# Local attention of the third layer: outputs made turned, and the inverse sums multiplied into the probabilities by GpSimd

## The chip, the cores and the metric

One NeuronCore of one Trainium2 chip runs the whole four-layer program. The metric is the device time of one execution in microseconds (us). TensorE (PE) multiplies matrices and transposes, VectorE (DVE) and ScalarE (ACT) read PSUM and SBUF, GpSimd (POOL) reads SBUF alone, SyncE (SP) issues DMAs.

## The reference, cut to what matters

The program has four layers of attention and feed-forward. The change is in the "ffn" part of layer L2 (the third), which is itself a small transformer of DEPTH 2 with 8 heads of 64. Its local attention looks at the own window of 64 tokens and the one before:

```python
sim = jnp.einsum('bhwid,bhwjd->bhwij', bq, bk)
sim = jnp.where(mask, -jnp.finfo(sim.dtype).max, sim)
attn = jax.nn.softmax(sim, axis=-1)
out = jnp.einsum('bhwij,bhwjd->bhwid', attn, bv)
...
o = o.transpose(0, 2, 1, 3).reshape(b, n, INNER)
x = x + o @ wo
```

The softmax divides each row of exponentials by its sum. That division can be done to the outputs (64 numbers a row) or to the probabilities (128 numbers a row).

## The kernel before, in words

`layer2` treats 16 batches of 256 tokens (two chunks of 128) one after the other, in software-pipelined rounds: `rounds` runs a few opening rounds, 13 "body" rounds, and closing ones. A round has 24 steps (`ROUND`): 0 to 15 are head pairs of the wide (forgetting) attention, 16 to 19 the four head pairs of the local attention of inner layer 0, 20 to 23 those of inner layer 1. Beside each step the list `BESIDE` puts other work: projections of queries and keys ("qk", l, i), their transposes ("qk_t"), norms, the feed-forward ("up", "down"), output products ("out"), and so on. A round mixes batches: "qk" of inner layer 0 belongs to the next batch ("ahead").

Each engine has its own program, which runs through the same steps in order and waits on semaphores. Nothing overtakes anything on one engine: the order of the calls in `one(rd)` is the order of the queue. PSUM is handed out by rings (`Ring`): A and B of one double bank each, C and G of two banks each. A use of a ring waits (`fill`) until the use before on that bank was read (`took`).

A local pair p at step t went like this:
- step t: TensorE `scores_local` (lines 1799 and 1808, ring A or B); VectorE `maxima` (L2215, the negated row maxima); ScalarE `probabilities_local` (L2102, four exponentials of 128x128 into `probs2`).
- step t+1: TensorE, at the end of its step ahead of the beside items, `turned` (L1862, four transposes of `probs2` into ring C); ScalarE `copies` (L2085) to `probs2T`.
- step t+2: TensorE `weighted` (L1894): `probs2T` is the stationary operand, the values with a column of ones the moving one, so each output row holds 64 outputs and its sum; VectorE `normalised_local` (L2244 reciprocal, L2247 two products) to `on2`.
- once two pairs are there: the item ("o", l, half): TensorE transposes `on2` (L1788), ScalarE copies it to `oT2` (L2151); then ("out", l) multiplies by `wo` (L1992).

Around it: "qk" is a TensorE product (L1969), a square on ScalarE (L2138), five VectorE instructions (L2331 to L2337) and three on GpSimd (L2046 add, L2047 power, L2050 product). VectorE may overwrite `rot` only when GpSimd has added the item before. "wide_k" and "wide_v" (step 19, L1939 to L1949) and "wide_q" (step 20, L1932) make the next batch's wide operands; ScalarE copies wide_k's bank to kT (L2126) and wide_q's in four instructions (L2121). GpSimd also issues two indirect gathers (L893) in steps 6 and 20. SyncE's two DMAs per ("v", l, 1) (`v2_half`) are neither moved nor passed.

## Time and profile before

| | |
|---|---|
| Median of three runs | 2799.08 us (2797.68 to 2801.95) |
| Profiled execution | 2800.63 us, span 2798.8 us |
| PE busy | 2436.5 us (87%) |
| DVE busy | 1936.4 us (69%) |
| ACT busy | 1672.6 us (60%) |
| POOL busy | 929.1 us (33%) |
| Mean granted TensorE clock | 0.945 |

Busy shares are means over layers that have different limits; the third layer takes about 700 to 2140 us of the span. A timeline row gives the start, the length and the idle time of the engine just before it with what ended it; consecutive instructions of one kind are merged (x4). Matmul ends are modelled, so the start of the next instruction says more than an end.

### The profile page before, as it was taken

How to read it: one execution, taken by the hardware profiler on the slowest of the kernel's cores; microseconds unless marked ns; L12 is line 12 of the kernel's file. 1: busy time of each engine (PE TensorE's matmuls, PEld its weight loads, DVE VectorE, ACT ScalarE, POOL GpSimd, SP SyncE). 2: the span in 40 equal slices, each digit the busy share in tenths (PEclk: the TensorE clock that was granted, in tenths of full speed). 3: DMA queues.
4: the chain of work that ended last, by engine and by line, in shares of the span. 5: the costliest groups of instructions: out<-in, count | busy, mean ns of one | idle time of the engine just before them, and what ended most of it. 6: DMA issues, size and time to landing. Idle time of an engine off the chain costs nothing. (4 is left out here: it accounts for less than half of the span.)

```text
span 2798.8 us, 76507 instructions
## 1 busy us (share of the span) xinstructions
PE 2436.5 (87%) x30232; PEld 1817.7 (65%) x30232; DVE 1936.4 (69%) x5802; ACT 1672.6 (60%) x3631; POOL 929.1 (33%) x916
## 2 busy tenths in 40 slices
PE   6858999996889999999999999999997668999975
PEld 6745677774556666666566666666565547998953
DVE  5556544444577777767677767767664498999999
ACT  3334555553445655555655655555553488999997
POOL 3325200003242444334442444334422172111156
PEclk9959999997899999999999999999998689999987
DMA  7201354553000000000000000000000014666611
GB/s 214 39 13 40 109 157 153 151 157 89 11 15 12 17 10 15 12 17 10 17 16 11 17 10 16 11 16 8 14 13 7 1 48 156 203 202 192 202 49 52
DMA packets 104303, 175.16 MB, mean 63 GB/s; under 512 B 16272, under 2 KB 73744, under 8 KB 103824
## 3 DMA queue, kind: packets, MB, share of 16 engines
q1 hardware_dynamic: 94608, 153.20, 18.4%
q0 software_dynamic: 8192, 16.79, 2.1%
q8 instruction: 246, 4.03, 0.6%
q14 instruction: 105, 0.86, 0.1%
q10 hardware_dynamic: 1152, 0.27, 0.0%
HBM read 130.50 MB, written 26.74 MB: 56 GB/s over the span
## 5 line engine op out<-in xcount | busy, mean ns | idle before, releaser
L2046 POOL TENSOR_TENSOR l_qk_raw<-l_qk_raw,l_rot 128x512 f32<-128x512 f32 x128 | 162.0, 1266 | 663.0 <-DVE l_ssm L2337 659.5
L257 PE MATMUL bank<-l_kT,l_qT 32*128 32x128 f32 (+1 forms) x3072 | 357.4, 352 | 8.5 <-DVE l_qm L1382 7.3
L257 PE MATMUL bank<-l_qm,l_kT 32*128 32x128 f32 (+1 forms) x3072 | 353.0, 348 | 0.0
L2078 ACT ACTIVATE l_probsT<-bank 128x768 f32<-128x768 f32 x256 | 207.6, 811 | 225.4 <-PE bank L257 225.2
L276 DVE TENSOR_REDUCE l_tops<-bank 128x2 f32<-128x256 f32 (+1 forms) x384 | 196.9, 513 | 146.7 <-PE bank L257 144.6
L893 POOL DMA_INDIRECT back<-sorted_y,pos x128 | 125.5, 980 | 378.5 <-DMA sorted_y<-l_y_tile 347.3
L2736 DVE RECIPROCAL l_rden<-l_den 128x256 f32<-128x256 f32 x128 | 223.9, 1749 | 18.4 <-ACT l_den L2654 17.3
L277 DVE TENSOR_REDUCE l_tops<-bank 128x2 f32<-128x512 f32 (+1 forms) x384 | 228.0, 594 | 0.0
L257 PEld LDWEIGHTS bank<-l_kT,l_qT 32*128 32x128 f32 x3072 | 207.2, 191 | 17.5 <-DVE l_qm L1382 9.4
L2047 POOL TENSOR_TENSOR l_rinv<-l_ssm,w_neg_half 128x8 f32<-128x8 f32 x128 | 211.7, 1654 | 0.0
L257 PEld LDWEIGHTS bank<-l_qm,l_kT 32*128 32x128 f32 x3072 | 204.6, 189 | 0.0
L245 PEld LDWEIGHTS bank<-masks 32*128 32x128 bf16 x6144 | 77.1, 93 | 187.8 <-DVE l_tops L277 126.3
L1301 ACT ACTIVATE l_probsT<-bank 128x768 f32<-128x768 f32 x128 | 103.7, 810 | 131.8 <-PE bank L257 131.8
L2588 POOL TENSOR_TENSOR l_attnT<-l_q_feat,l_rden 128x256 f32<-128x256 f32 x104 | 76.5, 735 | 312.6 <-DVE l_rden L2736 297.1
L2331 DVE TENSOR_REDUCE l_ss<-l_sq 128x8 f32<-128x512 f32 x128 | 87.5, 684 | 127.8 <-ACT l_sq L2138 127.7
L245 PE MATMUL bank<-masks 32*128 32x64 bf16 x6144 | 129.1, 192 | 51.4 <-DVE l_tops L277 41.4
L2102 ACT ACTIVATE l_probs<-bank,l_negmax 128x128 f32<-128x128 f32 x512 | 146.4, 379 | 41.4 <-DVE l_negmax L2215 41.4
L1969 PE MATMUL bank<-w_qkv,l_hT 128*128 128x512 f32 x256 | 148.6, 665 | 21.4 <-DVE l_rot L2335 17.7
L268 PE MATMUL bank<-l_probsT,l_vs 128*32 128x256 f32 (+1 forms) x3072 | 166.4, 335 | 0.5 <-ACT l_probsT L1301 0.5
L886 POOL DMA_INDIRECT sorted_x<-l_xn,pos x128 | 123.8, 967 | 127.8 <-DVE pos L1023 55.2
L2085 ACT ACTIVATE l_probs2T<-bank 128x512 f32<-128x512 f32 x128 | 77.2, 603 | 131.9 <-PE bank L1862 131.9
L2215 DVE TENSOR_REDUCE l_negmax<-bank 128x4 f32<-128x512 f32 x128 | 88.1, 688 | 83.0 <-PE bank L1808 83.0
(361 smaller groups left out, 6764.8 us busy)
## 6 DMA issues: line engine op xcount, KB each, us to landing
l_expert<-in_experts SPq DMA_DIRECT2D x72, 768.0 KB, 4.2
l_expert<-in_experts SPq DMA_DIRECT2D x72, 578.0 KB, 3.6
l_x_tile<-sorted_x SPq DMA_DIRECT2D x144, 64.0 KB, 4.1
sorted_y<-l_y_tile SPq DMA_DIRECT2D x144, 64.0 KB, 3.8
l_v_half<-l_v SPq DMA_DIRECT2D x32, 264.0 KB, 3.2
sorted_x<-x_all SPq DMA_DIRECT2D x18, 256.0 KB, 4.1
l_v_half<-l_v SPq DMA_DIRECT2D x32, 132.0 KB, 3.2
l_x<-in_x SPq DMA_DIRECT2D x8, 256.0 KB, 5.2
```

Of the source, the lines that this page charges most:

```text
L245: pe.matmul(diagonal(bank)[:, :, m * SLOT:(m + 1) * SLOT], mask[rows, m, :], g.eyes[rows, :, :], start=(m == 0), stop=False, skip_group_ch ...
L257: lasts.append(pe.matmul(bank[:, at:at + n * P], lhs[:, c * P:(c + 1) * P], rhs[:, x0 * P:(x0 + n) * P], start=False, stop=(i == 1), skip_ ...
L268: last = pe.matmul(bank[SLOT * j:SLOT * (j + 1), x0 * P:(x0 + n) * P], vs[:, c, h, :], pt[:, j, at:at + n * P], start=(i == 1), stop=(i == ...
L276: dve.tensor_reduce(tops[:, 0, :], two[:, :, 0:s], AX.X, ALU.max)
L277: return dve.tensor_reduce(tops[:, 1, :], two[:, :, s:AW], AX.X, ALU.max)
L893: pool.indirect_dma_start(q.back[:, c % GB, k, :], None, ybuf, bass.IndirectOffsetOnAxis(q.pos[:, k, c:c + 1], 0)).then_inc(gathered[c % G ...
L1969: G.filled(pe.matmul(b[:, :], hT[l][:, c * P:(c + 1) * P], w["qkv2"][:, l, (i // 2) * INNER:(i // 2 + 1) * INNER], start=True, stop=True), ...
L2046: pool.tensor_tensor(whole, whole, rot[:, :], ALU.add).then_inc(rinv_ready[l], 1)
L2047: pool.tensor_tensor(rinv[l][:, i, :], ssm[l][:, i, :], g.neg_half[:, 0:LH], ALU.pow).then_inc(rinv_ready[l], 1)
L2078: Bt.took(act.activation(probsT[:, (j // 2) % 2, 2 * (j % 2):2 * (j % 2) + 2, :], two[:, :, 0:AW], ACT.Exp), rd, use)
L2102: last = act.activation(probs2[:, p % 2, i, c, :], two[:, i, c * P:(c + 1) * P], ACT.Exp, bias=negmax2[:, p % 2, i, c:c + 1])
L2736: dve.reciprocal(rden[:, n % 3, :], den[:, n % 2, :]).then_inc(rden_ready, 1)
```

## The change

The values lose their column of ones. The row sums come from the sum output (`accum_out`) of the four exponentials on ScalarE. VectorE takes their reciprocals (`invert_local`) as its first work of step t+1, GpSimd multiplies `probs2` by them in place as its first work of step t+1, and TensorE transposes the result as its first work of step t+2 (before: t+1, behind the scores). `weighted` moves to step t+3 and swaps its operands: the values are stationary and `probs2T` moves, so the outputs come out turned (head dimension on the partitions). ScalarE copies them to `oT2` (`outputs_local`), which gets a half per inner layer. The "o" items with their transposes, their ring G uses and their copies are gone; ScalarE's `copies` moves to the head of its step.

```diff
...
     0: [('shift', 0), ('qk_t', 0, 0)],
-    1: [('apply', 0), ('o', 1, 0)],
-    2: [('o', 1, 1), ('normed', 0)],
+    1: [('apply', 0)],
+    2: [('normed', 0)],
     3: [('out', 1)],
...
     20: [('wide_q',)],
-    21: [('o', 0, 0), ('wide_o', 0)],
-    22: [('wide_o', 1), ('o', 0, 1), ('qk', 0, 3)],
+    21: [('wide_o', 0)],
+    22: [('wide_o', 1), ('qk', 0, 3)],
     23: [('out', 0), ('wide_out',)],
...
 AHEAD = ("stats", "norm", "xnT", "gates", "cumulate", "wide_q", "wide_k", "wide_v")
-FIRST = ("qk", "v", "qk_t", "hand", "local", "o", "out")
+FIRST = ("qk", "v", "qk_t", "hand", "local", "out")
 FRONT = ("hT", "qk", "v", "qk_t", "hand")
...
         x, y = ROUND[t - 4], ROUND[t - 5]
+        if w[0] == "local":
+            uses.append((("turned", *w[1:]), wraps(w, 2)))
         if v[0] == "wide" and v[1] % 2 == 1:
...
             uses.append((("sums", y[1] // 2), "wide"))
-        if w[0] == "local":
-            uses.append((w, wraps(w, 2)))
-        if v[0] == "local":
-            uses.append((("turned", *v[1:]), wraps(v, 1)))
+        if a[0] == "local":
+            uses.append((a, wraps(a, 3)))
     if name == "G":
...
         qkT = [sb(f"qkT{l}", [P, 2, IB, S]) for l in range(DEPTH)]
-        v2 = [sb(f"v2_{l}", [P, NC, LH, LV]) for l in range(DEPTH)]
-        v2_half = [sb(f"v2_half{l}", [P, NC, LH, LV]) for l in range(DEPTH)]
+        v2 = [sb(f"v2_{l}", [P, NC, LH, LD]) for l in range(DEPTH)]
+        v2_half = [sb(f"v2_half{l}", [P, NC, LH, LD]) for l in range(DEPTH)]
         negmax2 = sb("negmax2", [P, 2, 2, NC])
...
         probs2T = sb("probs2T", [P, 2, 2 * S])
-        rrow2 = sb("rrow2", [P, 2, NC, 2])
-        on2 = sb("on2", [P, NC, IB, P])
-        oT2 = sb("oT2", [P, IB, S])
+        sums2 = sb("sums2", [P, 2, 2, NC])
+        rrow2 = sb("rrow2", [P, 2, 2, NC])
+        oT2 = sb("oT2", [P, DEPTH, IB, S])
         st2 = Names()
...
             return "first" if l == 0 else ("tail" if t < lag else "front")
+
+        def local_behind(rd, t, lag):
+            use = ROUND[t - lag]
+            return [use] if use[0] == "local" and local_stream(use[1], t, lag) in KINDS[rd[0]] else []
...
                             _, l, p = use
-                            ring = A if LOCAL_BANKS["local", l, p] == "A" else Bt
-                            if t == 0:
-                                ring.wait_earlier(pe, rd)
-                            else:
-                                ring.wait_taken(pe, rd, ("local", l, p))
+                            pe.wait_ge(scaled[l], batch(rd, local_stream(l, t, 2)) * LPAIRS + p + 1)
                             b = C.fill(pe, rd, use)
...
                         for c in range(NC):
-                            for i in range(2):
-                                for side in range(2):
+                            for side in range(2):
+                                for i in range(2):
                                     at = (2 * i + c) * P + LD * side
-                                    last = pe.matmul(b[LD * side:LD * (side + 1), (2 * c + i) * LV:(2 * c + i + 1) * LV],
-                                                     probs2T[:, p % 2, at:at + LD], (v2_half[l], v2[l])[side][:, c, 2 * p + i, :],
+                                    to = c * P + LD * side
+                                    last = pe.matmul(b[LD * i:LD * (i + 1), to:to + LD],
+                                                     (v2_half[l], v2[l])[side][:, c, 2 * p + i, :], probs2T[:, p % 2, at:at + LD],
                                                      start=True, stop=True)
...
                         transposes(item, [qk_raw[l][:, i, j * P:(j + 1) * P] for j in range(IB)])
-                    elif name == "o":
-                        l, half = of
-                        if l == 1 and half == 0:
-                            C.wait_earlier(pe, rd)
-                        else:
-                            C.wait_taken(pe, rd, ("local", l, 2 * half + 1))
-                        transposes(item, [on2[:, c, 2 * half + j, :] for j in range(2) for c in range(NC)])
                     elif name == "out":
-                        b = G.fill(pe, rd, item, [("o", of[0], half) for half in range(2)])
+                        C.wait_taken(pe, rd, *(("local", of[0], p) for p in range(LPAIRS - 2, LPAIRS)))
+                        b = G.fill(pe, rd, item)
                         for c in range(NC):
                             for j in range(IB):
-                                last = pe.matmul(b[:, c * P:(c + 1) * P], oT2[:, j, c * P:(c + 1) * P],
+                                last = pe.matmul(b[:, c * P:(c + 1) * P], oT2[:, of[0], j, c * P:(c + 1) * P],
                                                  w["wo2"][:, of[0], j, :], start=(j == 0), stop=(j == IB - 1))
...
                 for t in range(STEPS):
+                    turned(t)
                     scores(t)
...
                     weighted(t)
-                    turned(t)
                     for item in beside(rd, t):
...
                 for t in range(STEPS):
+                    for _, l, p in local_behind(rd, t, 1):
+                        pool.wait_ge(rrow2_ready[l], batch(rd, local_stream(l, t, 1)) * LPAIRS + p + 1)
+                        whole = probs2[:, p % 2, :, :, :].rearrange("p i c k -> p (i c) k")
+                        pool.tensor_tensor(whole, whole, rrow2[:, p % 2, :, :].rearrange("p i c -> p (i c)").unsqueeze(2).to_broadcast(
+                            [P, 2 * NC, P]), ALU.mult).then_inc(scaled[l], 1)
                     for item in beside(rd, t):
...
                                         last = act.activation(probs2[:, p % 2, i, c, :], two[:, i, c * P:(c + 1) * P], ACT.Exp,
-                                                              bias=negmax2[:, p % 2, i, c:c + 1])
+                                                              bias=negmax2[:, p % 2, i, c:c + 1],
+                                                              accum_out=sums2[:, p % 2, i, c:c + 1])
                                 ring.took(last, rd, use)
+
+                def outputs_local(t):
+                    for use in held(rd, "C", t):
+                        if use[0] == "local":
+                            b = C.read(act, rd, use)
+                            C.took(act.activation(oT2[:, use[1], use[2], :], b[:, 0:S], ACT.Copy), rd, use)
...
                         G.took(act.activation(qkT[l][:, i // 2, :, c * P:(c + 1) * P], chunks(b[:, :], IB), ACT.Copy), rd, item)
-                    elif name == "o":
-                        half = of[1]
-                        b = G.read(act, rd, item)
-                        G.took(act.activation(oT2[:, 2 * half:2 * half + 2, :], chunks(b[:, :]), ACT.Copy), rd, item)
                     elif name == "up":
...
                 for t in range(STEPS):
+                    copies(t)
                     probabilities(t)
                     sums_copies(t)
-                    copies(t)
                     probabilities_local(t)
+                    outputs_local(t)
                     ups = [x for x in beside(rd, t) if x[0] == "up"]
...
-                def normalised_local(t):
-                    for use in held(rd, "C", t):
-                        if use[0] == "local":
-                            _, l, p = use
-                            of = local_stream(l, t, 2)
-                            b = C.read(dve, rd, use)[:, 0:NC * 2 * LV].rearrange("p (c i d) -> p c i d", c=NC, i=2)
-                            dve.reciprocal(rrow2[:, p % 2, :, :], b[:, :, :, LD]).then_inc(rrow2_ready[l], 1)
-                            dve.wait_ge(rrow2_ready[l], batch(rd, of) * LPAIRS + p + 1)
-                            for c in range(NC):
-                                last = dve.tensor_tensor(on2[:, c, p, :].rearrange("p (i d) -> p i d", i=2), b[:, c, :, 0:LD],
-                                                         rrow2[:, p % 2, c, :].unsqueeze(2).to_broadcast([P, 2, LD]), ALU.mult)
-                            C.took(last, rd, use)
+                def invert_local(t):
+                    for _, l, p in local_behind(rd, t, 1):
+                        ring = A if LOCAL_BANKS["local", l, p] == "A" else Bt
+                        if t == 0:
+                            ring.wait_earlier(dve, rd)
+                        else:
+                            ring.wait_taken(dve, rd, ("local", l, p))
+                        dve.reciprocal(rrow2[:, p % 2, :, :], sums2[:, p % 2, :, :]).then_inc(rrow2_ready[l], 1)
...
                 for t in range(STEPS):
+                    invert_local(t)
                     maxima(t)
...
                     normalised(t)
-                    normalised_local(t)
                     for item in beside(rd, t):
...
```

## Rows read from the trace of the kernel before

**Rows 1.** Window table of two stretches; columns: PE, PEld, DVE, ACT, POOL busy, clock, DMA, GB/s.

```profile
1085.00:1090.00 5.00, 4.43 (x51) 2.38 (x52) 4.57 (x13) 1.22 (x3) 4.82 (x5) 0.72 0.00 2
1190.00:1260.00 70.00, 65.93 (x948) 47.88 (x940) 47.03 (x153) 41.75 (x90) 23.74 (x21) 1.00 0.07 17
```

**Rows 2.** Timeline of ScalarE: start, length, engine, line, operation, tiles; kT copies.

```profile
1025.83 0.70 ACT L2126 ACTIVATE l_kT<-bank,w_slots 128x512 f32<-128x512 f32 x1
...
1117.27 0.70 ACT L2126 ACTIVATE l_kT<-bank,w_slots 128x512 f32<-128x512 f32 x1
...
1207.45 0.70 ACT L2126 ACTIVATE l_kT<-bank,w_slots 128x512 f32<-128x512 f32 x1
```

**Rows 3.** Timeline of GpSimd, 1190 to 1227; in brackets idle time and its releaser.

```profile
1196.31 1.27 POOL L2046 TENSOR_TENSOR l_qk_raw<-l_qk_raw,l_rot 128x512 f32<-128x512 f32 x1 [0.27 <-DVE l_ssm L2337]
...
1199.27 1.04 POOL L2050 TENSOR_TENSOR l_qk_raw<-l_qk_raw,l_rinv 128x512 f32<-128x512 f32 x1
1205.83 1.27 POOL L2046 TENSOR_TENSOR l_qk_raw<-l_qk_raw,l_rot 128x512 f32<-128x512 f32 x1 [5.52 <-DVE l_ssm L2337]
...
1209.99 1.03 POOL L893 DMA_INDIRECT back<-sorted_y,pos  x1 [0.16 <-issue]
```

**Rows 4.** Timeline of TensorE, 1190 to 1227 (steps 16 to 0 of one batch).

```profile
1196.20 0.66 PE L1862 MATMUL bank<-w_ident,l_probs 128*128 128x128 f32 x4
1196.70 0.60 PE L1788 MATMUL bank<-w_ident,l_qk_raw 128*128 128x128 f32 x4
...
1197.82 0.29 PE L245 MATMUL bank<-masks 32*128 32x64 bf16 x8
...
1199.81 0.27 PE L1894 MATMUL bank<-l_v_half,l_probs2T 128*64 128x66 f32 x1
...
1201.31 1.02 PE L1969 MATMUL bank<-w_qkv,l_hT 128*128 128x512 f32 x2
...
1205.82 0.63 PE L1939 MATMUL bank<-w_ident,l_cums 128*128 128x128 f32 x4 [0.38 <-DVE l_rot L2335]
...
1207.69 0.30 PE L1799 MATMUL bank<-masks,ident 64*64 64x256 bf16 x4
...
1214.87 0.41 PE L1788 MATMUL bank<-w_ident,l_on 128*128 128x128 f32 x2 [1.31 <-ACT l_qT L2121]
...
1223.50 0.29 PE L245 MATMUL bank<-masks 32*128 32x64 bf16 x8
```

**Rows 5.** Groups of ScalarE by line, 930 to 1930: busy us, mean ns; then idle.

```profile
L2102 ACT ACTIVATE l_probs<-bank,l_negmax 128x128 f32<-128x128 f32 x358 | 102.5, 380 | 29.2 <-DVE l_negmax L2215 29.2
...
L2138 ACT ACTIVATE l_sq<-bank 128x512 f32<-128x512 f32 x89 | 53.7, 603 | 54.1 <-PE bank L1969 54.0
L2091 ACT ACTIVATE l_sumsT<-bank 128x256 f32<-128x256 f32 x89 | 34.0, 383 | 10.3 <-PE bank L268 10.3
...
L2114 ACT ACTIVATE l_za<-l_ze 128x32 f32<-128x32 f32 x11 | 2.5, 229 | 0.3
```

**Rows 6.** Groups of VectorE by line, 930 to 1930.

```profile
L2215 DVE TENSOR_REDUCE l_negmax<-bank 128x4 f32<-128x512 f32 x89 | 61.2, 688 | 46.8 <-PE bank L1808 46.8
...
L2332 DVE TENSOR_TENSOR l_qk_raw<-bank,l_tables 128x512 f32<-128x512 f32 x89 | 60.7, 682 | 0.3
```

**Rows 7.** Timeline of ScalarE, 1190 to 1216.

```profile
1191.84 1.14 ACT L2102 ACTIVATE l_probs<-bank,l_negmax 128x128 f32<-128x128 f32 x4 [1.17 <-DVE l_negmax L2215]
...
1211.91 2.81 ACT L2121 ACTIVATE l_qT<-bank,w_slots 128x512 f32<-128x512 f32 x4
```

**Rows 8.** Groups of VectorE by line in the fourth layer, 2200 to 2799.

```profile
L2722 DVE DVE_READ_ACCUMULATOR l_k_feat<-bank,l_bk_one,l_exp_part 128x1 f32 x128 | 10.8, 84 | 0.0
```

**Rows 9.** Timeline of VectorE, step 16.

```profile
1194.21 0.69 DVE L2331 TENSOR_REDUCE l_ss<-l_sq 128x8 f32<-128x512 f32 x1 [0.36 <-ACT l_sq L2138]
```

**Rows 10.** Timeline of TensorE, the same step in two batches.

```profile
1085.54 0.29 PE L245 MATMUL bank<-masks 32*128 32x64 bf16 x16 [1.51 <-DVE l_tops L277]
...
1176.98 0.29 PE L245 MATMUL bank<-masks 32*128 32x64 bf16 x16 [1.51 <-DVE l_tops L277]
```

More of the change, by code:

```diff
@@ L1439 @@
 LD = 64
-LV = LD + 2
 LHALF = LD // 2
@@ L1677, in layer2 @@
         negmax2_ready = [sem(f"negmax2_ready{l}") for l in range(DEPTH)]
+        scaled = [sem(f"scaled{l}") for l in range(DEPTH)]
         rrow2_ready = [sem(f"rrow2_ready{l}") for l in range(DEPTH)]
@@ L2188, in _ @@
             for l in range(DEPTH):
-                dve.memset(v2[l][:, :, :, LD:LV], 0.0)
                 dve.memset(v2_half[l][0:LD, 0, :, :], 0.0)
@@ L2192, in _ @@
             dve.wait_ge(setup_done, 1)
-            for l in range(DEPTH):
-                dve.memset(v2[l][:, :, :, LD:LD + 1], 1.0)
             dve.memset(vs[:, :, :, DH:DH + 1], 1.0).then_inc(setup_done, 1)
```

## The prediction

> **What bounds the kernel now.** I read the window table first, to see where TensorE's time is lost. In the third layer's steady part (about 700 to 2140 us) TensorE is busy 65.9 of 70 us at full clock while VectorE has 47.0, ScalarE 41.8 and GpSimd 23.7 [rows 1]. So a wait of TensorE is paid in full, and idle time elsewhere is free. Second, ScalarE's timeline for one instruction that runs once a batch (the kT copy) gives the period: 1117.27 to 1207.45, 90.2 us a batch; the batch before took 91.4 [rows 2]. I come back to that 1.2 us. Third, I walked one batch in the timeline of each engine, because the change re-orders steps 16 to 23 and what matters is who is late there.
>
> The reader should see two things. On GpSimd one q/k item is three instructions back to back, 4.0 us from 1196.31 to 1199.27 + 1.04 [rows 3]. Items of batch n+1's first layer, ("qk",0,1), ("qk",0,2) and ("qk",0,3), sit in steps 16, 18 and 22, inside the local stretch; the first two start on GpSimd at 1196.31 and 1205.83 [rows 3]. And TensorE does not wait for any of them now: it starts step 18 at 1197.82, step 20 at 1207.69, the wrap to step 0 at 1223.50 [rows 4], while GpSimd is still working on them.
>
> **What the change removes.** 16 "o" transposes a batch. Four transposes of the same size take 0.50 us from the first to the next matmul (1196.20 to 1196.70 [rows 4]), so 2.0 us of TensorE a batch. Four ScalarE copies, sixteen VectorE products and eight reciprocals from PSUM go: free time on engines that are not the bound. The G ring has two "o" fewer in steps 21 and 22, so wide_o no longer shares a bank with wide_q, whose release costs TensorE 1.31 us now [rows 4].
>
> **What it adds.** Per pair: a reciprocal of 4 columns (under 0.2 us), one GpSimd product of 128x512, one ScalarE copy of 128x256 (0.38, as the sums copy [rows 5]), and a sum output on each of four exponentials. The GpSimd product has the shape of L2050: 1.04 us [rows 3]. The Trainium skill (GPSIMD Engine Reference, section 4.1, Engine selection) advises VectorE for elementwise products because GpSimd is about twice as slow on two inputs; VectorE's 0.68 for this size [rows 6] makes the row's ratio 1.5, and with a factor of 2 the product would be an estimated 1.36, about 1 us more a batch over three waits, 15 us in all. The sum below does not use that.
>
> The sum output has no row on ScalarE. Lower end: nothing, four exponentials stay 1.14 us [rows 7]. Upper end: each is followed by an instruction as long as ScalarE's shortest row (0.23) and no longer overlaps its neighbour, 4 x (0.38 + 0.23) = 2.4 us [rows 5]. VectorE's accumulator read takes 0.08 [rows 8], but the engine in question is ScalarE, so I take about 0.2 each: 1.9 us a pair.
>
> **The walk through one batch.** Times are those of the batch of the rows; what is not re-ordered keeps its row.
>
> Step 17. GpSimd's product for pair (0,0) is queued behind ("qk",0,1). VectorE feeds that item after waiting 0.36 for ScalarE's square, which sits behind the exponentials [rows 7, 9]; 0.8 longer exponentials push its 1196.31 to 1197.2 and its end to 1201.2. The product and the hand-overs give 1202.4. TensorE, whose new first job of step 18 is that transpose, arrives at 1197.82 - 0.50 = 1197.3. **Wait 5.1.** Queued behind it on TensorE: the wide scores, the scores of (0,2) and ("qk",0,2); ScalarE too, whose first job in the step is now the copy of that transpose.
>
> Step 18 to 20. From 1202.4: transpose 0.5, then masks, scores and sums 2.0 (1197.82 to 1199.81), so ("qk",0,2) at 1204.9 instead of 1201.31 [rows 4]. ScalarE does the exponentials of (0,2) first (scores at 1204.5, maxima 0.69 [rows 6], then 1.9): 1207.2; square 0.6 [rows 5]; VectorE with the hand-over 2.1 (its 1194.21 to GpSimd's 1196.31 [rows 3, 9]); GpSimd starts at 1210.0 and ends at 1214.0. The product of (0,2), queued behind, ends at 1215.1. TensorE has by then done step 19 and arrives at 1211.8 (wide_k waits for ("qk",0,2)'s bank until 1209.9, then 1.9 of wide_k and wide_v, as from 1205.82 to 1207.69 [rows 4]). **Wait 3.4**; step 20 begins at 1215.2 against 1207.69, 7.5 late.
>
> Step 20 to 22. The product of (0,3) and the two gather DMAs of step 20 (about 2.4 with issue, the first 1.03 [rows 3]) follow on GpSimd and are done by 1218.8, before the product of (1,0) can start at 1219.5: hidden. But ScalarE: scores of (1,0) at 1216.5, maxima 1217.3, exponentials 1219.2, output copy 1219.6, then wide_q's four copies, 2.81 [rows 7], to 1222.4, and only then the copy that frees the bank for the transpose of (1,0): 1223.0. TensorE arrives at 1220.6. **Wait 2.5** (today's 1.31 of the same origin is gone, so half of it is old). The outputs of (0,3) need a bank that ScalarE empties after the exponentials of (1,1), at 1225.3: **1.2 more**. ("qk",0,3) starts at 1226.4, after 0.5 + 0.7 of transpose and scores from 1223.1, that wait, the outputs 0.6 and wide_o 0.3.
>
> Step 22 to 0. ScalarE: exponentials of (1,2) to 1227.8, output copy, square 1228.8; VectorE 1230.9; GpSimd to 1235.0, the product of (1,2) to 1236.1. TensorE arrives at 1231.7. **Wait 4.5**; step 0 begins at 1236.2 against 1223.50. **A batch is 12.7 us longer.** In steps 1 and 2 one transposition replaces another, and steps 3 to 15 are as they were, so nothing is given back. With exponentials of 1.14 the five places where they are on the path give 3.8 back: 8.9. With 2.4 they add 2.5: 15.2.
>
> **The clock.** After a wait of only 1.51 us at 1085.54 the granted clock of the next stretch is 0.72, that is partly at 1.2 GHz [rows 1, 10], and this is the batch that took 91.4 instead of 90.2 [rows 2]: about 1.3 us for a drop. All four long waits exceed 1.51. A wait of the same 1.51 us at 1176.98, a batch later, left the clock alone, in the batch of 90.2 [rows 2, 10], and part of each slowed stretch is before another wait, so I count two drops, 2.6 us; bounds 0 and 5.2. The Trainium skill (TensorE: Matmul & The Clock Gate, Part 1) says the slow clock is the default and activity releases it; the 0.72 agrees, and a drop after each of the four waits would make the forecast 39 us more.
>
> **Sum.** 15 rounds hold local pairs of layer 0 together with the next batch's q/k (16 batches; the last has no successor). 15 x (12.7 + 2.6) = 230, and 3 for the unoverlapped last batch, where each pair is a plain chain: 233. The profiled execution took 2800.6 (span 2798.8), 1.5 above the median of the three runs, so the median becomes 2799 + 233 = 3032. The bounds give 2799 + 15 x 8.9 = 2933 and 2799 + 15 x 20.4 = 3105.
>
> **Rivals.**
> - Hidden product (faster). If the product lands before TensorE asks, the 2.0 of transposes and the 1.3 of the bank remain as gain: 15 x -3.3, about 2750. For it: GpSimd is idle two thirds of the time [rows 1], with a gap of 5.5 us [rows 3]. It decides at step 18: the q/k item would have to end by 1196.2 and ends at 1200.3. Chance 0.05.
> - One wait only. The first wait delays everything equally, and while TensorE stands the others catch up, so the second and third vanish: 5.1 a batch, 15 x 5.1 = 77, 2876. Against it: ("qk",0,2) and ("qk",0,3) are issued by TensorE itself after the wait, so their 4 us start later too. Chance 0.12.
> - The clock stays low. The local stretch, about 35 us with some 20 us of matmul, runs half at 1.2 GHz: 10 more a batch instead of 2.6, 15 x 22.7 = 340, 3140. For it: waits as long as these stand nowhere in the steady batches, so no row excludes it. Chance 0.10.
> - Gain and waits cancel: 2799, within 0.2% (what a measurement of this kernel can tell from no change). Chance 0.03.
>
> **How the numbers follow.** The forecast has 0.70. Its own range is 2933 to 3105; taking in the one-wait case gives 2865 to 3110 and leaves out the hidden product, the low clock and part of the tails. Slower by over 0.2%: 0.92; within: 0.03; faster: 0.05.
>
> **What would show it.** The period between kT copies near 105; TensorE waiting for the new GpSimd product at steps 18, 20 and 0, 3 to 5 us each and some 13 us a batch in all; at step 22 a wait for ScalarE; GpSimd's product starting within 0.2 us of the end of L2050's product of the same batch in steps 17, 19 and 23; a granted clock below 0.97 in the steady windows. It is wrong if the product starts as soon as its reciprocal is there, if TensorE's waits name another releaser, or if the period is under 95.

## The result and the profile after

The changed kernel takes 3067.94 us (median of 4 runs, 3064.81 to 3069.15) against 2800.51 us for the kernel before on the same chip: ratio 1.096, 95% interval 1.0945 to 1.0975, 267 us slower. The forecast was 3032 us, its range 2865 to 3110 us.

The page of the changed kernel, totals by engine (busy us, share, instructions) and the granted clock in 40 slices:

```profile
PE 2551.2 (83%) x29976; PEld 1892.1 (62%) x29976; DVE 1876.9 (61%) x5542; ACT 1730.9 (56%) x4207; POOL 1057.7 (34%) x1044
...
PEclk9869999988889898988998898899898768999997
```

TensorE has 256 matmul records fewer than before and 115 us more of busy time: its matmuls became slower, not more. VectorE lost 60 us, ScalarE gained 58 and GpSimd 129, with 128 instructions more, the products. No engine is near full, so the loss has to be looked for in waits and in the clock.

The period first, from ScalarE's timeline (start, length, operation) of the changed kernel, the same once-a-batch copy as in [rows 2]:

```profile
974.23 0.71 ACT L2133 ACTIVATE l_kT<-bank,w_slots 128x512 f32<-128x512 f32 x1
...
1083.59 0.71 ACT L2133 ACTIVATE l_kT<-bank,w_slots 128x512 f32<-128x512 f32 x1
...
1188.41 0.71 ACT L2133 ACTIVATE l_kT<-bank,w_slots 128x512 f32<-128x512 f32 x1
...
1298.25 0.71 ACT L2133 ACTIVATE l_kT<-bank,w_slots 128x512 f32<-128x512 f32 x1
...
1407.62 0.71 ACT L2133 ACTIVATE l_kT<-bank,w_slots 128x512 f32<-128x512 f32 x1
```

109.4 us in most batches, 104.8 in every fourth or so; 90 to 91.7 before. Now one long batch on TensorE, 1276 to 1386 (the number in brackets is the idle time just before, with what ended it). The first and the last row are its anchors, the product of the "gates" item in step 16 (line 1919; line 1918 in the kernel before).

```profile
1276.22 0.62 PE L1919 MATMUL bank<-w_f,l_xnT 128*128 128x16 f32 x4
...
1286.80 1.12 PE L1862 MATMUL bank<-w_ident,l_probs 128*128 128x128 f32 x4 [3.84 <-POOL l_probs L2038]
...
1300.97 0.65 PE L1862 MATMUL bank<-w_ident,l_probs 128*128 128x128 f32 x4 [3.11 <-POOL l_probs L2038]
...
1309.16 0.63 PE L1862 MATMUL bank<-w_ident,l_probs 128*128 128x128 f32 x4 [1.13 <-ACT l_probs2T L2085]
...
1310.83 0.34 PE L1895 MATMUL bank<-l_probs2T,l_v_half 128*64 128x64 f32 x4 [0.37 <-ACT l_oT L2111]
...
1320.85 1.12 PE L1862 MATMUL bank<-w_ident,l_probs 128*128 128x128 f32 x4 [3.50 <-POOL l_probs L2038]
...
1385.60 0.62 PE L1919 MATMUL bank<-w_f,l_xnT 128*128 128x16 f32 x4
```

The five waits stand where the walk put them: the product at steps 18, 20 and 0, ScalarE's two copies at step 22. The trace before has the anchors of that batch at 1191.13 and 1281.11:

```profile
1191.13 0.62 PE L1918 MATMUL bank<-w_f,l_xnT 128*128 128x16 f32 x4
...
1281.11 0.62 PE L1918 MATMUL bank<-w_f,l_xnT 128*128 128x16 f32 x4
```

So from step 16 to the start of step 0 the kernel before takes 1223.50 - 1191.13 = 32.4 us [rows 4] and the changed one 1320.85 - 1276.22 = 44.6: 12.3 more. From step 0 to the next step 16 it is 57.6 before and 64.75 after: **7.1 more, in steps that the change hardly touched**. GpSimd's timeline shows the origin of the waits:

```profile
1281.76 1.26 POOL L2046 TENSOR_TENSOR l_qk_raw<-l_qk_raw,l_rot 128x512 f32<-128x512 f32 x1 [0.41 <-DVE l_ssm L2334]
1282.98 1.65 POOL L2047 TENSOR_TENSOR l_rinv<-l_ssm,w_neg_half 128x8 f32<-128x8 f32 x1
1284.71 1.04 POOL L2050 TENSOR_TENSOR l_qk_raw<-l_qk_raw,l_rinv 128x512 f32<-128x512 f32 x1
1285.71 2.04 POOL L2038 TENSOR_TENSOR l_probs<-l_probs,l_rrow 128x512 f32<-128x512 f32 x2
```

and VectorE's shows when the factor for the first of the two merged products had been ready:

```profile
1281.59 0.17 DVE L2246 RECIPROCAL l_rrow<-l_sums 128x4 f32<-128x4 f32 x1
```

The reciprocals end at 1281.76, in the very moment when GpSimd begins the q/k item; the product starts at 1285.71, right behind that item's last instruction, 3.95 us later, and TensorE's transposes start 1.1 us after that. At steps 19 and 23 it is the same: the product follows the last instruction of the item.

```profile
1298.88 1.04 POOL L2050 TENSOR_TENSOR l_qk_raw<-l_qk_raw,l_rinv 128x512 f32<-128x512 f32 x1
1299.88 2.04 POOL L2038 TENSOR_TENSOR l_probs<-l_probs,l_rrow 128x512 f32<-128x512 f32 x2
...
1318.76 1.04 POOL L2050 TENSOR_TENSOR l_qk_raw<-l_qk_raw,l_rinv 128x512 f32<-128x512 f32 x1
1319.76 2.04 POOL L2038 TENSOR_TENSOR l_probs<-l_probs,l_rrow 128x512 f32<-128x512 f32 x2
```

The other half is in the window table (columns as in [rows 1]): the stretch from step 0 on in the changed kernel, then the rest of the batch.

```profile
1320.85:1340.00 19.15, 19.07 (x201) 14.27 (x202) 7.70 (x23) 3.91 (x8) 1.64 (x2) 0.58 0.01 2
1340.00:1385.50 45.50, 41.54 (x605) 25.91 (x604) 36.84 (x109) 25.34 (x40) 17.79 (x15) 1.00 0.06 14
```

and in the trace before, from its step 0 on:

```profile
1223.50:1242.00 18.50, 18.36 (x290) 13.21 (x290) 15.25 (x55) 7.77 (x13) 6.09 (x7) 1.00 0.02 4
```

TensorE is busy without a gap in both, but at a clock of 0.58, mostly its 1.2 GHz level, it gets 201 matmuls done where it got 290. The four transposes of L1862 take 1.12 us behind the waits of steps 18 and 0 and 0.65 at full clock.

### The profile page after: what moved, and what is told of

Same layout as the page of the kernel before. It is cut to its first block and busy times, and to the rows that moved or that the text cites. A ratio compares the mean times of both kernels' runs of the same rounds, so it can differ in the third digit from the quotient of the medians.

```text
span 3067.4 us, 76375 instructions
## 1 busy us (share of the span) xinstructions
PE 2551.2 (83%) x29976; PEld 1892.1 (62%) x29976; DVE 1876.9 (61%) x5542; ACT 1730.9 (56%) x4207; POOL 1057.7 (34%) x1044
## 5 line engine op out<-in xcount | busy, mean ns | idle before, releaser
L257 PE MATMUL bank<-l_kT,l_qT 32*128 32x128 f32 (+1 forms) x3072 | 389.8, 377 | 7.7 <-DVE l_qm L1382 6.9
L257 PE MATMUL bank<-l_qm,l_kT 32*128 32x128 f32 (+1 forms) x3072 | 371.9, 363 | 0.0
L1862 PE MATMUL bank<-w_ident,l_probs 128*128 128x128 f32 x512 | 103.0, 337 | 179.6 <-POOL l_probs L2038 159.9
L2102 ACT ACTIVATE l_probs<-bank,l_negmax 128x128 f32<-128x128 f32 x512 | 181.2, 370 | 111.7 <-DVE l_negmax L2216 109.6
L257 PEld LDWEIGHTS bank<-l_kT,l_qT 32*128 32x128 f32 x3072 | 227.0, 208 | 14.9 <-DVE l_qm L1382 8.9
L257 PEld LDWEIGHTS bank<-l_qm,l_kT 32*128 32x128 f32 x3072 | 216.5, 199 | 0.0
L1862 PEld LDWEIGHTS bank<-w_ident,l_probs 128*128 128x128 f32 x512 | 76.3, 176 | 205.9 <-POOL l_probs L2038 168.5
L245 PE MATMUL bank<-masks 32*128 32x64 bf16 x6144 | 135.5, 196 | 52.5 <-DVE l_tops L277 43.0
L1970 PE MATMUL bank<-w_qkv,l_hT 128*128 128x512 f32 x256 | 155.7, 695 | 19.0 <-DVE l_rot L2332 16.6
L2038 POOL TENSOR_TENSOR l_probs<-l_probs,l_rrow 128x512 f32<-128x512 f32 x128 | 131.1, 1039 | 101.7 <-DVE l_rrow L2246 101.7
```

The costliest lines, as they stand in the source:

```text
L245: pe.matmul(diagonal(bank)[:, :, m * SLOT:(m + 1) * SLOT], mask[rows, m, :], g.eyes[rows, :, :], start=(m == 0), stop=False, skip_group_ch ...
L257: lasts.append(pe.matmul(bank[:, at:at + n * P], lhs[:, c * P:(c + 1) * P], rhs[:, x0 * P:(x0 + n) * P], start=False, stop=(i == 1), skip_ ...
L1862: last = pe.transpose(b[:, j * P:(j + 1) * P], probs2[:, p % 2, i, c, :], g.ident[:, :])
L1970: G.filled(pe.matmul(b[:, :], hT[l][:, c * P:(c + 1) * P], w["qkv2"][:, l, (i // 2) * INNER:(i // 2 + 1) * INNER], start=True, stop=True), ...
L2038: pool.tensor_tensor(whole, whole, rrow2[:, p % 2, :, :].rearrange("p i c -> p (i c)").unsqueeze(2).to_broadcast([P, 2 * NC, P]), ALU.mult ...
L2102: last = act.activation(probs2[:, p % 2, i, c, :], two[:, i, c * P:(c + 1) * P], ACT.Exp, bias=negmax2[:, p % 2, i, c:c + 1], accum_out=su ...
```

## The experiments

Theory **Q**: the product's place in GpSimd's in-order queue, behind the q/k item of the same step, costs the time. Rival **L**: the chain itself (reciprocal, product, hand-overs) is too long, wherever it is queued. Rival **O**: the one-wait case of the prediction, in which the later waits only follow from the first. In the second half it is about theory **C**, that the waits are paid a second time by the clock. Every ratio is against the kernel before, run on the same chip in the same series; its median there lay between 2793.99 and 2800.51 us, so a difference of medians between two series is good to some 7 us and the ratios are the fairer measure.

**q/k items behind the next product.** In steps 16, 18 and 22 GpSimd keeps the q/k item back until the product at the head of the next step has been issued.

```diff
...
+                later = []
...
-                    for item in beside(rd, t):
+                    items, later = later + beside(rd, t), []
+                    if t in (16, 18, 22):
+                        later, items = [x for x in items if x[0] == "qk"], [x for x in items if x[0] != "qk"]
+                    for item in items:
```

> The changed kernel with one edit: GpSimd's q/k items of steps 16, 18 and 22 are put in its queue behind the product of the following step instead of ahead of it; same instructions, same engines. Theory Q: the product of (0,0) starts with its reciprocal, the waits at steps 18, 20 and 0 fall below 0.7 us each (a wait of about 1 us may come at step 19, where the next product now stands behind the moved item), period 91-95, time 2800-2870. Rival L: the waits stay within 1 us of 3.84, 3.11 and 3.50, time 3000 or more. Rival O (only the first wait matters, the others are its echo): same as Q here; e5 tells it apart.

Measured: 2861.7 us, ratio 1.0233 (1.0208 to 1.0259), period 95.5 us. A change of order on one engine, with not one instruction more or less, takes back 206 of the 267 us (204 by the ratios). That speaks for Q and against L. The waits of steps 18, 20 and 0 are gone; what is left of waiting for the product stands at steps 19, 22 and 1 (and 0.43 at step 21):

```profile
1225.22 0.66 PE L1862 MATMUL bank<-w_ident,l_probs 128*128 128x128 f32 x4 [1.05 <-POOL l_probs L2039]
...
1237.26 0.66 PE L1862 MATMUL bank<-w_ident,l_probs 128*128 128x128 f32 x4 [1.22 <-POOL l_probs L2039]
...
1250.05 0.66 PE L1862 MATMUL bank<-w_ident,l_probs 128*128 128x128 f32 x4 [1.49 <-POOL l_probs L2039]
```

These transposes are at 0.66 again. GpSimd's timeline shows why waits remain: the item that was kept back now stands ahead of the product of the step after.

```profile
1228.62 1.27 POOL L2050 TENSOR_TENSOR l_qk_raw<-l_qk_raw,l_rot 128x512 f32<-128x512 f32 x1
1229.86 1.65 POOL L2051 TENSOR_TENSOR l_rinv<-l_ssm,w_neg_half 128x8 f32<-128x8 f32 x1
1231.58 1.04 POOL L2054 TENSOR_TENSOR l_qk_raw<-l_qk_raw,l_rinv 128x512 f32<-128x512 f32 x1
1232.58 1.09 POOL L2039 TENSOR_TENSOR l_probs<-l_probs,l_rrow 128x512 f32<-128x512 f32 x1
```

The product shown is that of step 21; the waits of 1.05 and 1.49 us come from the items kept back from steps 16 and 22 in the same way, and between the product shown and the wait of 1.22 stand the two gathers. Short as the waits are, most of what is left is the clock. Two whole batches of this trace, from step 16 to step 16, with the same four waits:

```profile
1213.51:1308.99 95.48, 86.55 (x1188) 58.40 (x1187) 62.88 (x185) 54.80 (x142) 45.51 (x40) 0.95 0.05 13
1402.87:1494.37 91.50, 82.16 (x1188) 55.36 (x1186) 62.86 (x185) 54.81 (x142) 45.49 (x40) 1.00 0.06 14
```

In the first, the granted clock is 0.60 in the 12.95 us from the end of the wait of 1.49 us on; in the second it is 1.00 there. That is 4.0 us of a batch of 95.5, most of its 5.5 us above the 90 of the kernel before.

**Only step 22's item behind the product.** The same edit with `t in (22,)`.

> As e4, but only the q/k item of step 22 is put behind the product. Theory Q with the clock: the wait at step 0 (3.50 us) goes and with it the long stretch at 1.2 GHz behind it (17 us in most batches), worth another 4 to 7 us, so the period is 98-102 and the time 2910-2960. Theory Q without the clock (the wide steps are as fast at the lower clock, being bound by other engines): 3.5 us a batch alone, period 106, 3010-3025. Rival O: the waits at 18 and 20 stay, so nothing but the 3.5 at most, and less if the wait moves to step 1.

Measured: 2982.69 us, ratio 1.0674 (1.065 to 1.0699), periods of 101 to 106 us; it fell between the two ranges. 85 us less than the changed kernel is 5.7 us a batch (5.3 by the ratios), although the wait of step 0 was 3.50 in all and a new one of 0.9 to 1.3 us stands at step 1: a wait is worth more than its length, though less than the larger gain on record. It also speaks against O, since the last wait has a price of its own.

**No product.** GpSimd's product is left out and TensorE waits for the reciprocal alone; the probabilities stay unnormalised.

```diff
-                    for _, l, p in local_behind(rd, t, 1):
-                        pool.wait_ge(rrow2_ready[l], ...)
-                        ...
-                        pool.tensor_tensor(whole, whole, rrow2[...], ALU.mult).then_inc(scaled[l], 1)
...
-                            pe.wait_ge(scaled[l], ...)
+                            pe.wait_ge(rrow2_ready[l], ...)
```

> The changed kernel without GpSimd's product (the probabilities stay unscaled, so the local attention is not normalised); TensorE waits for VectorE's reciprocal instead. It prices the product and its queue together, with the later transposes, the sum outputs and the turned outputs kept. Theory Q: period 88-91, 2750-2800, within 25 us of e1. Rival L: 2880 or more, since the chain up to the reciprocal is unchanged.

Measured: 2789.54 us, ratio 0.9972 (0.9962 to 0.9982), period 89.3 us. The product with its place in the queue costs 278 us, and this is the floor: even with the product at no cost at all, everything else of the change is worth 0.3%, 0.7 us of a usual batch (89.28 against 89.98) instead of the 3.3 that the hidden-product rival counted. The waits of TensorE in that kernel (total, count, longest) tell where the rest went:

```profile
PE bank L1862 <- ACT l_probs2T L2080: 16.4, 12, 1.4
...
PE bank L1895 <- ACT l_probs2T L2080: 12.9, 26, 0.6
```

29.3 us in 12 batches, 2.4 us a batch of waiting for ScalarE's copy, in place of the 1.31 us wait and the 2.0 us of transposes that went.

**Product on VectorE.** The same multiplication, straight behind the reciprocal on VectorE.

```diff
-                    for _, l, p in local_behind(rd, t, 1):
-                        ...
-                        pool.tensor_tensor(whole, whole, rrow2[...], ALU.mult).then_inc(scaled[l], 1)
...
+                        dve.wait_ge(rrow2_ready[l], batch(rd, local_stream(l, t, 1)) * LPAIRS + p + 1)
+                        ...
+                        dve.tensor_tensor(whole, whole, rrow2[...], ALU.mult).then_inc(scaled[l], 1)
```

> The changed kernel with one edit: VectorE multiplies the probabilities, right behind its reciprocal; GpSimd has only its old work. Theory Q (the product is late because it queues behind a q/k item of 4.0 us on GpSimd): the waits at steps 18, 20 and 0 (3.84, 3.11, 3.50 us in one batch of the changed kernel) fall below 0.7 each, the granted clock of a steady batch rises from 0.88 to 0.97 or more, the period falls from 109.4 to 88-92 us and the time to 2760-2820. Rival L (the longer chain itself, with sum outputs, reciprocal and a product anywhere, is what TensorE waits for): waits over 1.5 us stay at each of the three steps, period 98 or more, 2900 or more.

Measured: 2888.83 us, ratio 1.0332 (1.0309 to 1.0355), period 95.5 us. The waits for the product fell to 0.76 us at most, near the 0.7 of Q, but the time expected for it, 2760 to 2820, was missed by 69 us. VectorE's timeline shows something that no row of before could:

```profile
1321.83 1.78 DVE L2244 TENSOR_TENSOR l_probs<-l_probs,l_rrow 128x512 f32<-128x512 f32 x1
...
1326.06 0.73 DVE L2244 TENSOR_TENSOR l_probs<-l_probs,l_rrow 128x512 f32<-128x512 f32 x1
...
1331.72 1.78 DVE L2244 TENSOR_TENSOR l_probs<-l_probs,l_rrow 128x512 f32<-128x512 f32 x1
```

The same instruction takes 0.73 or 1.78 us. The long ones start beside GpSimd's addition, whose own next instruction is then 0.45 us longer than its usual 1.65:

```profile
1321.80 1.26 POOL L2041 TENSOR_TENSOR l_qk_raw<-l_qk_raw,l_rot 128x512 f32<-128x512 f32 x1 [0.41 <-DVE l_ssm L2333]
1323.02 2.10 POOL L2042 TENSOR_TENSOR l_rinv<-l_ssm,w_neg_half 128x8 f32<-128x8 f32 x1
```

**The two kept apart.** The kernel with the product on VectorE, where GpSimd's items of steps 16, 18 and 22 also wait for VectorE's product of the next step.

```diff
+                            if t in (16, 18, 22):
+                                for _, l2, p in local_behind(rd, t + 1, 1):
+                                    pool.wait_ge(scaled[l2], batch(rd, local_stream(l2, t + 1, 1)) * LPAIRS + p + 1)
                             whole = qk_raw[l][:, i, :]
```

> The kernel with the product on VectorE, where GpSimd's q/k items of steps 16, 18 and 22 wait until VectorE's product of the next step is done, so the two no longer run at once. Theory P (the product and GpSimd's addition hinder each other): the products of 1.78 us, three a batch, fall to 0.7-0.8, GpSimd's power of 2.10 to 1.65, and the 3.2 us of VectorE so freed show in the period, 95.5 to 92-94.5 us, 2840 to 2875 us. Rival V (the product's place in VectorE's own order, ahead of the next maxima and behind a wait for the exponentials, costs the time): the products get shorter too, but the period stays at 95-96 us and the time at 2880 to 2900 us.

Measured: 2825.45 us, ratio 1.0107 (1.0092 to 1.0122), period 91.65 us in most batches. An added wait made the kernel 63 us faster: theory P, even below its range. Groups of the two engines (count, busy us, mean ns): the product has one length, the power is back at its own.

```profile
L2247 DVE TENSOR_TENSOR l_probs<-l_probs,l_rrow 128x512 f32<-128x512 f32 x85 | 58.8, 692 | 2.9
```

```profile
L2045 POOL TENSOR_TENSOR l_rinv<-l_ssm,w_neg_half 128x8 f32<-128x8 f32 x87 | 144.6, 1662 | 0.0
```

The other 31 us above the kernel before were not taken apart; VectorE's wait for the exponentials at the head of its step (up to 2.2 us in the trace of the run above) is a candidate, only argued.

**q/k items taken apart.** To free the product of GpSimd's queue altogether, the addition of the three items goes behind the next step's product, the power and the product of q/k one step later still.

```diff
...
+                    while scales and t:
+                        scale(*scales.pop(0))
+                    while adds:
+                        add(*adds[0])
+                        scales.append(adds.pop(0))
...
-                        if item[0] == "qk":
+                        if item[0] == "qk" and t in (16, 18, 22):
+                            adds.append((item, n))
+                        elif item[0] == "qk":
```

> The change with the q/k items of steps 16, 18 and 22 taken apart on GpSimd: the addition goes behind the next step's product, the power and the product with it behind the step after that (for step 22's behind the rstd of step 0), so no wait of GpSimd for VectorE stands ahead of a product. Theory Q (the place of the product in GpSimd's queue costs the time): the waits that the re-ordered queue still had, 1.05 + 0.43 + 1.22 + 1.49 = 4.2 us a batch, fall below 1.5 us together, the period of a batch goes from 95.5 to 90 to 92 us and the time to 2795 to 2830 us (2789.5 without any product is the floor). Rival T (what is left in the re-ordered queue is the length of reciprocal, product and semaphores themselves): the waits stay at 3 us a batch or more and the time at 2845 us or above.

Measured: 2807.21 us, ratio 1.0054 (1.0037 to 1.0071), periods of 89.4 to 93 us. The time is inside Q's range; by the ratios 254 of the 267 us are gone with every instruction of the change in place. TensorE still waits up to 2.0 us for one product, 11 times in 12 batches, where Q had less than 1.5, and GpSimd's timeline shows that product, of pair (1,0), behind the gathers of step 20, which the prediction had called hidden:

```profile
1304.03 1.03 POOL L893 DMA_INDIRECT back<-sorted_y,pos  x1 [0.16 <-issue]
1305.37 0.96 POOL L893 DMA_INDIRECT back<-sorted_y,pos  x1 [0.30 <-issue]
1306.36 1.05 POOL L2054 TENSOR_TENSOR l_probs<-l_probs,l_rrow 128x512 f32<-128x512 f32 x1
```

**The gathers behind the product too.** The kernel just told of, with one more edit:

```diff
...
-                            if c < CH:
+                            if c < CH and t == 20:
+                                gathers.append(c)
+                            elif c < CH:
                                 gather_pool(pool, g, s, ybuf, gathered, c)
```

> The kernel with the q/k items taken apart, and the two gather DMAs of step 20 put behind GpSimd's next product too. In its trace one wait for the product is left, 1.99 us at step 22: the reciprocal was ready at 1303.2, the product started at 1306.36, right behind the second gather. Theory Q (only the place in the queue counts): that wait goes, the period falls from 90-92.5 to 89.5-91 us and the time from 2807 to 2785-2800 us, no worse than the kernel before. Rival: the step is then held by ScalarE's copy (1.4 us at that place in the kernel without any product), and the time stays within 5 us of 2807.

Measured: 2797.57 us, ratio 1.0008 (0.9999 to 1.0017), period 89.4 us in most batches: the kernel before and this one can't be told apart. No wait of TensorE for the product is left among its waits; what holds it is the same copy of ScalarE as without any product:

```profile
PE bank L1862 <- ACT l_probs2T L2107: 17.8, 13, 1.4
...
PE bank L1895 <- ACT l_probs2T L2107: 12.5, 25, 0.6
```

It is the best version with the whole computation that these runs found, and it doesn't beat the kernel before.

**TensorE kept busy in its waits.** The changed kernel, with 24 transposes of the identity into the bank that the next transposes overwrite, just ahead of the waits of steps 18, 20 and 0.

```diff
+                            b = C.fill(pe, rd, use)
+                            for k in range(24 if t in (0, 18, 20) else 0):
+                                pe.transpose(b[:, k % 4 * P:(k % 4 + 1) * P], g.ident[:, :], g.ident[:, :])
                             pe.wait_ge(scaled[l], batch(rd, local_stream(l, t, 2)) * LPAIRS + p + 1)
-                            b = C.fill(pe, rd, use)
```

> The change, with 24 transposes of the identity into the bank that the next transposes overwrite, on TensorE just ahead of its wait for the product at steps 18, 20 and 0. They fill 3.1 to 3.8 us in which TensorE only waits. Theory C (the waits cost twice: once as waits, and once more as stretches at the 1.2 GHz level behind them): the waits for the product end no earlier, but the granted clock of a batch rises from 0.88-0.93 to 0.97 or more, the period falls from 109.4 and 104.8 to 102 to 104 us and the time to 2960 to 2995 us. Rival N (the slow stretches cost nothing, since VectorE or ScalarE set the pace in them): the time stays within 15 us of 3068.

Measured: 2967.65 us, ratio 1.063 (1.0612 to 1.0648), period 100 to 101 us, even below C's. 72 useless matmuls a batch made the kernel 100 us faster (92 by the ratios). The window table of the steady part and TensorE's timeline at step 0, where the filling stands in the place of the wait:

```profile
960.19:2172.63 1212.44, 1088.73 (x15099) 765.86 (x15098) 734.63 (x2193) 658.76 (x1706) 538.69 (x463) 0.99 0.05 12
```

```profile
1280.87 2.78 PE L1859 MATMUL bank<-w_ident 128*128 128x128 f32 x24
1284.54 0.66 PE L1864 MATMUL bank<-w_ident,l_probs 128*128 128x128 f32 x4 [0.89 <-POOL l_probs L2040]
```

The step still begins with the product and not before, yet the clock is 0.99 instead of the changed kernel's 0.89:

```profile
974.23:2164.83 1190.60, 1005.31 (x13046) 683.83 (x13046) 673.31 (x2014) 607.50 (x1563) 496.99 (x428) 0.89 0.05 11
```

From step 16 to step 0 this kernel takes 41.9 us in the batches that are at full clock throughout, every other one (44.6 without the filling; 43.0 in the rest, at a clock of 0.96 in the first 40 us), from there to the next step 16 58.2 (64.75), read from the same two anchors in its trace. So C holds: 2.7 and 6.5 us of a long batch were the clock.

**Kept busy at step 0 alone.** The same with `t == 0`.

> The same 24 transposes at step 0's wait alone. Theory C: the stretch of 17 us at the 1.2 GHz level behind step 0's wait goes, and with it 5 to 7 us of most batches: period 102.5 to 104.8 us, 2965 to 3000 us; the clock of a batch at 0.94 to 0.96. Rival N: within 15 us of 3068. If the step-0 stretch is only part of the loss after step 0, the period ends at 104.8 us in all batches (what three or four batches of the change have already), 3000 us.

Measured: 3004.59 us, ratio 1.0754 (1.0736 to 1.0772), periods of 103.2 to 104.8 us; the time lies just above C's 3000. The long batches are gone and the stretch behind step 0 is at full clock:

```profile
1304.65:1324.00 19.35, 18.84 (x303) 13.57 (x304) 14.02 (x48) 8.19 (x14) 4.80 (x6) 1.00 0.03 8
```

303 matmuls in 19.35 us, against 201 in 19.15. Of the 100 us of the clock, 63 lie behind step 0's wait and 37 behind the other two (58 and 35 by the ratios).

**The sum output alone.** The kernel before, with a sum output on its local exponentials into a tile that nothing reads.

```diff
                                                               bias=negmax2[:, p % 2, i, c:c + 1],
+                                                              accum_out=sums2[:, p % 2, i, c:c + 1])
```

> The kernel before, with a sum output (into a tile that nothing reads) on the third layer's local exponentials and nothing else of the change. It prices that edit alone. In the change's trace four exponentials with their reads of the sum take 1.5 us against 1.14 us in the trace before, so 0.36 us a pair, 8 pairs a batch, 120 pairs: if all of it were on the path 43 us, 2840 us. Theory Q puts nothing of it on the path: 2790 to 2812 us. The prediction's price of 0.76 us a pair, all on the path, would give 2890 us.

Measured: 2820.59 us, ratio 1.0099 (1.0082 to 1.0116): 26.5 us, 0.21 us for each of 128 pairs. Q's range for it was missed by 9 us, since some of it is on the path after all. The groups of ScalarE in this run:

```profile
L2103 ACT ACTIVATE l_probs<-bank,l_negmax 128x128 f32<-128x128 f32 x385 | 136.4, 376 | 37.5 <-DVE l_negmax L2217 37.5
L2103 ACT ACTIVATION_READ_ACCUMULATOR l_probs<-bank,l_negmax 128x1 f32 x385 | 83.3, 216 | 0.0
```

Each exponential is followed by a second instruction of 0.216 us that largely lies beside its neighbours.

| Kernel | Median us | Ratio to before | Period, us |
|---|---|---|---|
| changed | 3067.94 | 1.096 | 109.4 / 104.8 |
| TensorE busy at step 0 | 3004.59 | 1.0754 | 103 to 105 |
| step 22's item behind | 2982.69 | 1.0674 | 101 to 106 |
| TensorE busy in three waits | 2967.65 | 1.063 | 100 to 101 |
| product on VectorE | 2888.83 | 1.0332 | 95.5 |
| three items behind | 2861.7 | 1.0233 | 95.5 |
| product on VectorE, kept apart | 2825.45 | 1.0107 | 91.7 |
| items taken apart | 2807.21 | 1.0054 | 89.4 to 93 |
| and gathers behind | 2797.57 | 1.0008 | 89.4 |
| no product | 2789.54 | 0.9972 | 89.3 |

## Why the prediction came out as it did

The sign, the mechanism and the place of all five waits were right; two terms of the sum were mis-sized, in opposite directions, and partly cancelled.

- **The queue.** The product starts the moment the q/k item ends, at steps 17, 19 and 23, as the walk had it [rows 3 for the item's length]. Taking the items out of its way gives back 254 of the 267 us by the ratios. Right, and shown.
- **The waits.** Forecast 5.1, 3.4, 2.5 + 1.2 and 4.5 us; measured 3.84, 3.11, 1.13 + 0.37 and 3.50. All too long. One cause is the price of the sum output: 1.9 us for four exponentials was taken between the bounds, and they take 1.5 (1276.93 to 1278.43 in the changed trace). The walk has them on the path in five places, so 5 x 0.4 = 2.0 us too much. At step 18 TensorE also arrived 0.57 us later than the walk had it (1282.96 against an anchor of 1276.22, 6.74 us, where the walk has 6.17), which shortens the wait and not the batch.
- **The length of a batch up to step 0.** Forecast 12.7 us more, measured 12.3. This agreement is worth less than it seems: with TensorE at full clock it is 41.9 - 32.4 = 9.5. The walk was 3 us too long, 2.0 of them the sum output and the rest not taken apart, and 2.7 us of slowed matmuls filled the gap. That the two agree is luck.
- **The clock: the step that failed.** It had two drops at 1.3 us, 2.6 us a batch, with 5.2 as the bound. The price came from one drop in the trace of before [rows 1, 2, 10], where the clock stood at 0.72 for a short stretch. Here it is 9.2 us in a long batch, beyond that bound, of which 6.5 belong to the one stretch behind step 0: TensorE works there without a gap, so each slowed matmul is paid in full. Over the whole kernel the clock is worth at least the 92 us (by the ratios; 100 by the medians) that filling the waits gave back, against 15 x 2.6 = 39; the waits with everything else are the other 167 to 175, against 194. The rival in which the clock stays low had the direction (10 us a batch more) but put it into the local stretch; most of it came behind the stretch, in steps that the walk had called unchanged. The Trainium skill (TensorE: Matmul & The Clock Gate, Part 1) has the slow clock as the default that activity releases; the run with useless transposes, 0.89 to 0.99, agrees.
- **Hidden at step 20.** In the changed kernel the two gathers are hidden, as said: GpSimd's product of (1,0) waits 0.56 us for its reciprocal after them (at 1304.93). But they were hidden only behind the other waits: with those gone, they made the last one, 1.99 us in the trace of the kernel with the items taken apart. "Hidden" should have carried the price of its cover, here 10 to 13 us of the whole kernel (ratio 1.0054 against 1.0008).
- **The gain of a hidden product**, 3.3 us a batch, counted what was removed and not what comes next: 0.7 was measured, since ScalarE's copy is late in the same steps.
- **The unoverlapped last batch.** Forecast 3 us. Behind the last kT copy the changed kernel takes 792.8 us and the one before 776.4, 16.4 more; a round in full swing has 13.7 more between this copy and the next step 16 (1298.25 to 1385.60 against 1207.45 to 1281.11), so 2.7 remain.

Open is why one batch in four has only a short slowed stretch behind the same wait of 3.50 us at step 0 (period 104.8), and why one batch with the re-ordered queue stayed at full clock behind the same 1.49 us.

## What to carry to other kernels

When a short instruction is added to an engine that is mostly idle, look at what stands ahead of it in that engine's queue at the moment its input is ready, and move the long item that nobody waits for behind it: here the order alone, gathers included, was worth some 265 us (ratio 1.096 against 1.0008) and the 128 added products some 10 (1.0008 against 0.9972). A wait of TensorE costs its length and, in most batches here, then the matmuls behind it at the lower clock; price the second part over the gapless work that follows, not over the wait. And a gain from removed work is only what lies between it and the next thing that is late.

## What the runs showed of the hardware

- A two-input product of VectorE in SBUF (128x512, fp32) takes 0.69 us alone and 1.78 us when it starts 0.03 us after a GpSimd addition of 1.26 us: it ends 0.59 us after GpSimd's next instruction begins, and that one grows from 1.65 to 2.10. The Trainium skill (SBUF — State Buffer, section SBUF: two separate sides) describes the port pair that the two engines share as an exclusive lock, taken for a whole instruction, also by a VectorE operation with two SBUF inputs against a GpSimd operation that reads SBUF; the spans above agree with that roughly (the product ends 0.55 us after the addition, against its 0.69 alone), and letting GpSimd wait until VectorE was done was worth 63 us.
- A sum output on ScalarE is an instruction of its own, 0.208 us in the changed kernel, that overlaps the next exponential: four exponentials go from 1.14 to 1.5 us, 0.09 us each.
- Useless matmuls in a wait can pay: 72 a batch took 92 to 100 us off 3068.
- A wait of 1.49 us of TensorE was followed by a stretch at a clock of 0.60 in most batches and by none in one, with 95.5 and 91.5 us for the batch.
